# A key chunk's rotation add one head step later on VectorE, with GpSimd's multiplications on an earlier schedule

**Profiler page.** The page is one execution under the profiler, slowest core; times in us unless marked ns, Lnnn a source line. Parts: engine busy times, 40 slices in busy tenths (PEclk is TensorE's granted clock), DMA queues, the critical chain, the costliest instruction groups (busy, mean ns, idle before and its releaser), DMA issues.

```text
span 575.0 us, 9999 instructions
## 1 busy us (share of the span) xinstructions
PE 530.1 (92%) x3799; PEld 352.6 (61%) x3803; DVE 482.6 (84%) x716; ACT 363.4 (63%) x442; POOL 153.4 (27%) x186
## 2 busy tenths in 40 slices
PE   7999955789999999999999999999989998996896
PEld 3876722356666666666666666666667773454442
DVE  3588796899989999999999999999977366489986
ACT  1133460978788688687786886887885334896142
POOL 2359943101112202202102102201000001598401
PEclk9999996999999999999999999999998998999799
DMA  8998127599999999999999999999999989100001
GB/s 315 338 364 255 63 49 174 159 203 196 201 193 204 200 190 204 210 212 210 206 199 205 203 196 203 197 201 205 196 194 181 273 358 395 82 0 1 1 0 38
DMA packets 287806, 107.41 MB, mean 187 GB/s; under 512 B 276896, under 2 KB 277920, under 8 KB 286368
## 3 DMA queue, kind: packets, MB, share of 16 engines
q1 hardware_dynamic: 287776, 107.01, 85.6%
HBM read 37.26 MB, written 0.52 MB: 66 GB/s over the span
## 4 chain that ended last, share of the span: by engine, by line
PE 63%; DVE 18%; DMA 5%; issue 5%; ACT 4%; POOL 4%; SPq 0%; DVEq 0%; ACTq 0%
PE ps L646 16%; PE ps L648 8%; PE ps L628 8%; PE ps L630 8%; PE ps L629 8%; DMA pT<-split 4%; PE ps L748 4%; DVE rows L1233 3%; POOL qrope L480 2%; DVE split L1215 2%; DVE qrope L1265 2%; DVE qrot L1271 1%; DVE KL L1253 1%; PE ps L677 1%; PE ps L850 1%
## 5 line engine op out<-in xcount | busy, mean ns | idle before, releaser
L646 PE MATMUL ps<-pT,VH 128*128 128x256 f16 x1024 | 196.8, 274 | 1.9 <-DMA pT<-split 1.9
L648 PE MATMUL ps<-pT,VL 128*128 128x128 f16 x1024 | 183.4, 220 | 0.0
L1233 DVE TENSOR_SCALAR_CACHE_REDUCE rows<-ps,qback 128x1024 f32<-128x1024 f32 x128 | 163.6, 1280 | 17.5 <-PE ps L630 16.8
L1003 ACT ACTIVATE split<-rows,rz 128x2048 f16<-128x2048 f32 x64 | 124.8, 1995 | 67.5 <-DVE rz L1184 67.4
L1215 DVE SCALAR_TENSOR_TENSOR split<-rows,rz,split 128x2048 f16<-128x2048 f32 x64 | 150.3, 2350 | 1.3 <-issue 1.2
L989 ACT ACTIVATE rows<-rows,negm 128x2048 f32<-128x2048 f32 x64 | 127.2, 1988 | 0.2 <-DVE negm L1238 0.2
L646 PEld LDWEIGHTS ps<-pT,VH 128*128 128x128 f16 x1024 | 100.5, 98 | 42.8 <-DMA pT<-split 4.9
L648 PEld LDWEIGHTS ps<-pT,VL 128*128 128x128 f16 x1024 | 100.6, 98 | 27.3
L628 PE MATMUL ps<-KH,qcur 128*128 128x512 f16 x256 | 97.8, 382 | 14.0 <-DVE qcur L1290 10.7
L509 POOL TENSOR_TENSOR ctx_c<-acc 128x128 f32<-128x128 f32 x32 | 24.4, 762 | 296.8 <-ACT acc L978 296.8
L629 PE MATMUL ps<-KL,qcur 128*128 128x512 f16 x256 | 97.5, 381 | 0.0
(11 more groups left out here) (172 smaller groups left out, 656.1 us busy)
## 6 DMA issues: line engine op xcount, KB each, us to landing
w_sb<-w SPq DMA_DIRECT2D x3, 2816.0 KB, 15.8
wq_sb<-wq SPq DMA_DIRECT2D x4, 1024.0 KB, 8.6
wo_sb<-wo SPq DMA_DIRECT2D x16, 256.0 KB, 4.5
wkcq_sb<-wkcq SPq DMA_DIRECT2D x4, 768.0 KB, 9.3
keys<-ctxT SPq DMA_DIRECT2D x8, 256.0 KB, 7.7
stage<-ctxT SPq DMA_DIRECT2D x16, 128.0 KB, 8.0
stage<-kcos SPq DMA_DIRECT2D x8, 256.0 KB, 7.8
stage<-ksin SPq DMA_DIRECT2D x8, 256.0 KB, 9.3
```

Source lines behind the costliest of these rows:

```text
L646: nc.tensor.matmul(bank(6 + r % 2, 0, 256), VH[:, 4 * b + k, :], p.rearrange("p x q -> p (x q)"), start=(b == 0 and k == 0), stop=False)
L648: last = nc.tensor.matmul(bank(6 + r % 2, 0, 128), VL[:, 4 * b + k, :], p[:, 0, :], start=False, stop=(b == 7 and k == 3))
L1003: nc.scalar.activation(split[:, split_slot(r, half), :, 0, :], rows[:, k, half * 2048:(half + 1) * 2048].rearrange("p (b k) -> p b k", k=1 ...
L1233: nc.vector.tensor_scalar(rows[:, k, c * 1024:(c + 1) * 1024], ps[:, score_bank(s) * 512:(score_bank(s) + 2) * 512], qback[:, r // 2:r // ...
```

**Old kernel.**

| | before |
|---|---|
| median of 3 runs | 576.0 us |
| profiled execution, its own time | 576.91 us |
| span of the trace | 575.0 us |
| granted clock, mean | 0.979 |
| busy share of the span: PE / VectorE / ScalarE / GpSimd | 92% / 84% / 63% / 27% |
| busy in 15 to 75 us: PE / VectorE / GpSimd | 57.4 / 45.1 / 41.6 us |
| busy in 75 to 90 us: PE / VectorE | 5.25 / 14.61 us |
| VectorE idle before the key adds (L1277), until GpSimd's L491 | 11.0 us, 6 times |
| a key multiplication on GpSimd (L490, L491), median | 1.28 and 1.27 us |
| key add on VectorE (L1277), shortest / median | 0.69 / 2.28 us |
| first score matmul (L628), idle before it | starts at 92.60 us, 10.67 us until qcur (L1290) |

**Task.**

```python
q_hk = (hidden_q @ Wq.T).reshape(Bv, Sv, H, K)            # 256 tokens, 16 heads
q_big = jnp.einsum('bshk,hkq->bshq', q_hk, w_kc_q)
q_big = _apply_rope(q_big, sin_q[None, :, None, :], cos_q[None, :, None, :])
kv_r = _apply_rope(kv_c, sin_k[None], cos_k[None])        # 4096 keys x 128
q_r = jnp.einsum('bshq,hqr->bhsr', q_big, W_qr)
k_r = jnp.einsum('bld,hdr->bhlr', kv_r, W_kr)
scores = jnp.einsum('bhsr,bhlr->bhsl', q_r, k_r)
attn = jax.nn.softmax(scores, axis=-1)
ctx_c = jnp.einsum('bhsl,bld->bhsd', attn, kv_r)
```

**Change tried.** KEY_STEP gives GpSimd's steps. ScalarE's sum of absolute values stays two steps behind GpSimd. VectorE's add was one step behind and is now two. The steps, chunk by chunk:

| chunk | 0 | 1 | 2 | 3 | 4 | 5 | 6 | 7 |
|---|---|---|---|---|---|---|---|---|
| GpSimd before / after | 0 / 0 | 3 / 2 | 5 / 4 | 7 / 6 | 8 / 8 | 10 / 9 | 11 / 10 | 12 / 11 |
| VectorE before / after | 1 / 2 | 4 / 4 | 6 / 6 | 8 / 8 | 9 / 10 | 11 / 11 | 12 / 12 | 13 / 13 |

```diff
-    KEY_STEP = (0, 3, 5, 7, 8, 10, 11, 12)
+    KEY_STEP = (0, 2, 4, 6, 8, 9, 10, 11)
...
-                if p - 1 in KEY_STEP:
-                    n = KEY_STEP.index(p - 1)
+                if p - 2 in KEY_STEP:
+                    n = KEY_STEP.index(p - 2)
                     dve.wait_ge(kmul_done, 2 * n + 2)
                     key = slice(n * 512, (n + 1) * 512)
                     nc.vector.tensor_tensor(keys[:, key], keys[:, key], stage[:, n % 4, 0], ALU.add).then_inc(kr_done, 1)
```

**Estimate beforehand.** VectorE's start on head 12's rotation was taken as the bound, then TensorE; start loss and later gain nearly cancel. 576.0 - 1.7, less faith in full recovery, gave 574.5 us, with 573.3 to 576.5 holding it 8 times in 10.

**After the run.** Run time stayed within half a per cent, down by 0.31%.

| | before | after |
|---|---|---|
| median, 20 executions each | 577.12 us | 575.2 us |
| lowest to highest | 574.88 to 579.23 | 572.32 to 577.73 |
| ratio, 95% interval | | 0.9969, 0.9954 to 0.9984 |
| profiled execution, its own time | 576.91 us | 577.73 us |
| span of its trace | 575.0 us | 575.8 us |

By the ratio the change took about 1.8 us off, and the interval (0.9 to 2.7 us) lies clear of no change. The profiled execution of after is the slowest of its 20, at a low granted clock. So its trace is read here up to the first score matmul, and the end of its span is not compared with the span of before.

What follows compares the result with a forecast made beforehand.

Steps and rivals of the forecast that it cites:

- The bound up to head 12: Up to 72 us TensorE has hardly a gap; what counts is when VectorE can begin head 12's rotation, before at 71.6 us.
- The cost at the start: GpSimd multiplies chunk 1 between sums of heads 0 and 1; head 1's sum ends 2.3 us later, delaying W_qr.
- What TensorE makes up: Five pair periods up to head 12 take 42.55 instead of 44.70 us, 2.15 less; head 12's matmul again ends near 69.7.
- The step that was mis-sized: VectorE's key adds: the later add removes the 1.7 us wait for GpSimd and 1.6 us of the add, five times.
- The rival with a second stall: GpSimd's sums of heads 7 to 9 come late, TensorE stalls 2 to 3 us more, time 577.5 us; chance of slower 0.14.
- the chain behind head 12's rotation: Scale, KL, qcur and scores, after head 12's rotation begins 1.7 us earlier, move by about that.

**Why the prediction was right, and which term was mis-sized.**

**Main cause.** VectorE came late to head 12's rotation because two of its last three key adds (chunks 5 and 7) waited for GpSimd's second multiplication (1.7 to 1.8 us) and then took 2.28 us beside GpSimd's sum. With the change the key adds wait for nothing and take 0.7 to 1.2 us. TensorE then releases head 12's rotation, at 69.62 us instead of 71.48. VectorE is busy from there to the first score matmul, which starts at 90.84 instead of 92.60 us, 1.76 us earlier. The kernel became 1.8 us faster (577.12 to 575.2, ratio 0.9969). With chunk 7 alone put back, the first score matmul fell back to 91.85 and 0.6 to 0.9 us of gain were left. With only chunks 5 to 7 changed it came at 91.18, with 0.7 to 1.0 us. With GpSimd's new steps but VectorE one step behind it as before, it came at 93.11 and the kernel took 577.9 us, against 577.0 for the kernel before and 575.4 for the changed one beside it. That last run shows that the later add makes the gain. That the 1.76 us at the first score matmul are the 1.8 us at the end is not shown; see "The clock, and the way to the end".

**The bound up to head 12.** The prediction said that TensorE has hardly a gap there and that VectorE's freedom at head 12 is what counts. Right: when TensorE lost 1.65 us to its clock in one trace of the changed kernel, the rotation moved by 1.65; when its first wait was shortened by 1.58 us (chunk 1 multiplied one step later), the rotation moved by 1.34, less than the wait because a new one of 0.18 us came behind it.

**The cost at the start.** It put head 1's sum 2.3 us later, and the W_qr matmul of 26.91 us with it. Measured: 29.05, 2.14 us later, as the matmul had 0.2 us to spare before.

**What TensorE makes up.** It said that pair periods of 8.51 us would take back 2.15 us by 71.6. Measured: W_qr matmuls at 29.05 and 71.63, five periods of 8.52. It put head 12's matmul near 69.7 us and the rotation 1.7 us earlier. Its own figures (71.6 before, 69.7 after) give 1.9; measured 1.86, and 1.76 at the first score matmul.

**The step that was mis-sized.** The prediction took 1.7 us of waiting and 1.6 us of the add off five times. The six waits that the records of before hold add up to 11.0 us and are all gone, but an add does not always fall to 0.69 us: four of the eight took 0.99 to 1.16, as they now start inside one of GpSimd's operations. The waits were five of 0.97 to 1.83 us and one of 2.8, ahead of the add of chunk 0. VectorE's busy time fell by 6.2 us (482.6 to 476.4), not by the 8 of five times 1.6. It didn't matter, since only the last adds were in the way. At the first score matmul chunk 7 carries 1.0 us of the 1.76 and chunk 5, by the trace, the rest, and with chunks 0 to 4 as before it lost only 0.34 us. "Five times" says little about where the gain lies.

**The rival with a second stall.** The prediction's way to a slower kernel was that GpSimd, with multiplications in four steps in a row, brings its sums late and stops TensorE for another 2 to 3 us. It did not stop TensorE: W_qr of heads 8 and 9 started at 63.12 without a wait. It was close, as the sum it needs ended at 62.6. With chunks 0 to 4 as before that sum ended at 63.45, and TensorE waited 0.38 us; with VectorE one step behind, it ended at 65.28, and TensorE waited 1.07.

**The clock, and the way to the end.** The prediction let the chain behind head 12's rotation move as a whole and its 1.7 us come off the time. Up to the first score matmul that held in two of three traces (in the second, TensorE's clock and the 128x2 operation of 1.88 us cost 3.2 us). Behind it no trace of the changed kernel keeps the lead. The table gives the lead over the trace before in us (less than nothing: later), and the kernel's half-clock stretch from the first score matmul on:

| profiled execution | first score matmul | its half-clock stretch | second L662, near 103 us | first L748, near 477 us | end of the execution |
|---|---|---|---|---|---|
| before | | 2.9 | | | 576.91 us |
| changed, first trace | 1.76 | 5.8 | 0.39 | -0.84 | -0.82 |
| changed, second trace | -1.43 | 3.8 | -1.87 | -1.09 | 0.62 |
| changed, third trace | 1.77 | 5.1 | 0.70 | 1.32 | 3.02 |
| chunk 1 one step later | 3.12 | 5.3 | 2.00 | 2.43 | 4.13 |
| chunk 7 put back | 0.75 | 3.4 | 0.49 | 0.39 | 0.39 |
| chunks 5 to 7 alone | 1.42 | 3.0 | 1.38 | 1.41 | 1.43 |
| VectorE one step behind | -0.51 | 3.3 | -0.70 | -1.23 | -1.23 |

In all three traces of the changed kernel TensorE ran at half clock for longer there than before, and 0.4 to 1.4 us were lost by it. More came or went later. In 425 to 440 us the clock was 0.89 before, 0.77 in the first trace of the changed kernel and 1.00 in the other two. At 477 us the same eight matmuls took 5.37 us before and in the first trace, and 3.67 in the second and third:

```profile
477.16 5.37 PE L748 MATMUL ps<-wink_sb,hTn 128*128 128x512 f32 x8 [0.64 <-ACT hTn L1024]
```
```profile
475.84 3.67 PE L748 MATMUL ps<-wink_sb,hTn 128*128 128x512 f32 x8 [0.64 <-ACT hTn L1024]
```

Whether the earlier start brings either with it, the longer half clock at the scores or the shorter one later, stays open. Over all executions the mean clock is the same: 0.9800 in 54 of the kernel before and 0.9806 in 40 of the changed one. At an equal mean clock the gain is there: with 0.982 the kernel before took 576.0 us (26 executions) and the changed one 573.9 (21), with 0.979 they took 577.3 (22) and 575.6 (7). So the gain is not a matter of a higher mean clock. But that the forecast 1.7 us, the 1.76 us at the first score matmul and the 1.8 us at the end agree so closely is in part luck.

**The number.** The forecast of 574.5 us started from 576.0, the median of three executions, where 20 had 577.12. That is 1.1 us too low, while the change of 1.5 us was 0.4 too small beside the 1.9 between the medians; together they make the 0.7 us by which the level was missed.

**What the change leaves.** Its cost at the start, the first wait of TensorE (1.92 us), is real. With chunk 1 multiplied one step later, behind head 1's sum, TensorE's first wait fell from 1.93 to 0.35 us and the first score matmul started at 89.48, another 1.35 us earlier. At a mean clock of 0.982 the time was 572.9 against 573.9 us, but the medians of all executions (574.35 and 573.88) don't confirm it.

**What to carry to other kernels.**

When two engines hand work to each other and share something, put the consumer one step further behind: the wait goes, and the operation can slip in ahead of the other engine's instead of sharing its time. Count only the instances that stand between the bounding engine and the next common point; waits ahead of an engine that is waiting for a third one anyway are free. Follow the lead past that point too: here 1.76 us at the first score matmul were 0.39 twelve us later in one trace. And look at where the earlier producer now stands in its own queue: here two multiplications ahead of one small sum cost TensorE 1.9 us.

**What the runs showed of the hardware.**

- An add of VectorE and a sum of GpSimd, both from and to SBUF, hardly run side by side. Started 0.05 us ahead of the sum, the add took 0.69 us and the sum 2.32 instead of 1.81; started 0.07 us behind it, the add took 2.28 and the sum 1.81. The Trainium skill, page "SBUF — State Buffer", section "SBUF: two separate sides", calls the shared port pair "an exclusive lock, not a bandwidth split" that goes to whoever starts first. The adds agree with it to 0.15 us: strictly one behind the other, the add of 2.28 us would have taken 2.43 (1.74 + 0.69).
- Who starts first by the record does not always win, which differs from that page. A VectorE operation of 128x2 elements recorded 0.04 to 0.05 us ahead of the sum took 0.23 us in seven traces and 1.88 in the eighth, with the same order and nearly the same distance; two traces of one and the same kernel differ in it. That is 1.65 us on the critical path.
- TensorE's granted clock fell to half behind a wait of 1.94 us in an otherwise busy stretch (0.70 over 28 to 32 us), in one of four traces with such a wait (three of the changed kernel, one with chunk 7 put back). In the four traces with a shorter wait there, or none, it was not seen: the clock was 1.00 in 28 to 32 us before, with chunks 5 to 7 alone changed, with chunk 1 later, and with VectorE one step behind (1.54 us of wait). Whether the wait brings it about, and how often, stays open.
- Executions of one program differ by 5 to 6 us here (the changed kernel: 572.3 to 577.9 in 40), and some 70% of the variance goes with the mean granted clock (0.73 in 54 executions of the kernel before, 0.72 in the 40). Executions of equal mean clock still differ by 2 to 4 us, so a difference of 0.3% between two kernels needs many executions and can't be read from two traces.
